# Register loads by fours, adds of the combine moved, and 30 spare identity products in the attention of a recurrence and mixture-of-experts kernel

## What was changed

It has three parts. First, SyncE, ScalarE, VectorE and TensorE load four registers from the table at once, every fourth block, where each loaded one register for every block. Second, the sums of the token tiles are dealt out anew: in the loop VectorE adds tiles 0 to 9, one add a step (tile 8 from step 114, not 113, and tile 9 from step 120), and no longer two a step from tile 8 on; after the loop it adds tiles 10, 11 and 15; TensorE sums tiles 12, 13 and 14 after the loop, in three PSUM banks, without its waits for the last block's scaled output and for the sum of tile 13; ScalarE copies these three out and stores them. The loads of tiles 14 and 15 are each cut in three, with a semaphore each. Third, TensorE's order of stages in the attention gets 30 products of the identity with the projection weights, into PSUM banks that hold nothing at the time: 5, 6, 5 and 14 of them at four places. Nobody reads their results.

```diff
--- before.py
+++ after.py
@@ -57,10 +57,13 @@
     VE = EARLY_PHASES * E
     FAR = float(1 << 22)
     RING = 6
-    PE_SUM = NT - 2
+    PE_SUMS = (12, 13, 14)
+    PE_SUM_BANKS = (4, 5, 0)
+    PIECES = 3
+    IN_PIECES = (14, 15)
     LOAD_AT = {0: 70, 1: 73, 2: 76, 3: 79, 4: 94, 5: 97, 6: 100, 7: 103, 8: 117, 9: 119, 10: 121, 11: 123}
-    ADD_AT = {0: 66, 1: 72, 2: 78, 3: 84, 4: 90, 5: 96, 6: 102, 7: 108, 8: 113, 9: 117, 10: 121, 11: 125}
-    ADD_RATE = {n: 1 if n < 8 else 2 for n in range(NT)}
+    ADD_AT = {0: 66, 1: 72, 2: 78, 3: 84, 4: 90, 5: 96, 6: 102, 7: 108, 8: 114, 9: 120}
+    QUADS = 4
 
     xt_d = x.rearrange("b (t p) d -> b p t d", p=P)
     out_d = out.rearrange("b (t p) d -> (b t) p d", p=P)
@@ -178,7 +181,6 @@
                         (2, 0): (0, 1), (2, 1): (4, 5), (3, 0): (0, 1), (3, 1): (4, 5)}
         after_loop = xs[:, :, :].rearrange("p s r -> p (s r)")
         PROD = [after_loop[:, n * SEQ:(n + 1) * SEQ] for n in range(4)]
-        SUMMED = after_loop[:, 0:D]
         scratch = [0]
 
         def table_scratch(n):
@@ -271,6 +273,7 @@
         s_y = sem("block_out")
         s_ys = [sem(f"block_scattered{i}") for i in range(NY)]
         s_cin = [sem(f"choices_loaded{i}") for i in range(NT)]
+        s_piece = {(n, q): sem(f"choice_piece{n}_{q}") for n in IN_PIECES for q in range(PIECES)}
         s_fin = sem("token_tile_summed")
         s_sump = sem("token_tile_psum")
         s_fin_act = sem("token_tile_summed_act")
@@ -376,12 +379,16 @@
 
             rows_scattered(0, EARLY_CHUNK + 1)
 
+            first_rows = [sp.alloc_register(f"first_row{q}") for q in range(QUADS)]
+
             def load_block(j, slot, taken):
 
+                if slot % QUADS == 0:
+                    sp.reg_load(first_rows, tabs[0:1, bass.ds(j, QUADS)])
                 if taken is not None:
                     sp.wait_ge(s_xtp, taken)
                     sp.wait_ge(s_meta, taken)
-                row = sp.value_load(tabs[0:1, bass.ds(j, 1)], min_val=0, max_val=E * CAP - P)
+                row = sp.snap(first_rows[slot % QUADS], min_val=0, max_val=E * CAP - P)
                 sp.dma_start(xs[:, slot, :], bucket_ap[bass.ds(row, P), :]).then_inc(s_xs[slot], 16)
 
             def load_choices(n):
@@ -390,7 +397,14 @@
                     sp.wait_ge(s_resid, B)
                 else:
                     sp.wait_ge(s_fin, n - RING + 1)
-                sp.dma_start(RINGS[:, n % RING].rearrange("p k d -> p (k d)"), choice_t[NT - 1 - n]).then_inc(s_cin[n], 16)
+                ring = RINGS[:, n % RING].rearrange("p k d -> p (k d)")
+                if n in IN_PIECES:
+                    part = TOPK * D // PIECES
+                    for q in range(PIECES):
+                        sp.dma_start(ring[:, q * part:(q + 1) * part],
+                                     choice_t[NT - 1 - n][:, q * part:(q + 1) * part]).then_inc(s_piece[n, q], 16)
+                else:
+                    sp.dma_start(ring, choice_t[NT - 1 - n]).then_inc(s_cin[n], 16)
 
             for j in range(EARLY_BLOCKS):
                 load_block(j, j % NXS, j - NXS + 1 if j >= NXS else None)
@@ -407,11 +421,12 @@
             for n in range(NT):
                 if n not in LOAD_AT:
                     load_choices(n)
-            for n in range(NT):
-                if n not in LOAD_AT and n != PE_SUM:
-                    sp.wait_ge(s_fin, n + 1 if n < PE_SUM else n)
+            by_vector = [n for n in range(NT) if n not in PE_SUMS]
+            for n in by_vector:
+                if n not in ADD_AT:
+                    sp.wait_ge(s_fin, by_vector.index(n) + 1)
                     sp.dma_start(out_d[n], resid[:, n, :]).then_inc(s_out, 16)
-            sp.wait_ge(s_out, 16 * (NT - len(LOAD_AT) - 1))
+            sp.wait_ge(s_out, 16 * (len(by_vector) - len(ADD_AT)))
 
 
         @block.gpsimd
@@ -647,13 +662,14 @@
                 act.wait_ge(s_gup, j + 1)
                 A(sg[:, r, :], PS[:, 2 + r, 0:P], ACT.Silu).then_inc(s_sg, 1)
 
-            expert = act.alloc_register("expert_of_block")
-
-            def weights(j, r):
-
-                act.reg_load(expert, tabs[0:1, bass.ds(j + P, 1)])
-                first = act.snap(expert, min_val=0, max_val=(E - 1) * EW)
-                A(ws[:, r, :], W[:, bass.ds(first, KD * 2 * P)], ACT.Copy)
+            experts_of = [act.alloc_register(f"expert_of_block{q}") for q in range(QUADS)]
+
+            def weights(j, u):
+
+                if u % QUADS == 0:
+                    act.reg_load(experts_of, tabs[0:1, bass.ds(j + P, QUADS)])
+                first = act.snap(experts_of[u % QUADS], min_val=0, max_val=(E - 1) * EW)
+                A(ws[:, u % 2, :], W[:, bass.ds(first, KD * 2 * P)], ACT.Copy)
 
             def rows_t(j, r):
 
@@ -667,7 +683,7 @@
 
             def step(s, u):
                 if not isinstance(s, int) or s < BLOCKS:
-                    weights(s, u % 2)
+                    weights(s, u)
                     rows_t(s, u % 2)
                 if not isinstance(s, int) or 1 <= s <= BLOCKS:
                     silu(s - 1, (u - 1) % 2)
@@ -688,16 +704,17 @@
             stored = 0
             for s in range(UNROLL_AT, BLOCKS + 2):
                 step(s, s)
-                if stored in ADD_AT and ADD_AT[stored] + TOPK // ADD_RATE[stored] + 1 <= s:
+                if stored in ADD_AT and ADD_AT[stored] + TOPK + 1 <= s:
                     store(stored)
                     stored += 1
-            for n in range(stored, len(LOAD_AT)):
+            for n in range(stored, len(ADD_AT)):
                 store(n)
-            act.wait_ge(s_sump, 1)
-            A(SUMMED, PS[:, 0, 0:D], ACT.Copy).then_inc(s_fin_act, 1)
-            act.wait_ge(s_fin_act, 1)
-            act.dma_start(out_d[PE_SUM], SUMMED).then_inc(s_out_act, 16)
-            act.wait_ge(s_out_act, 16 * (len(LOAD_AT) + 1))
+            for q, n in enumerate(PE_SUMS):
+                act.wait_ge(s_sump, q + 1)
+                A(resid[:, n, :], PS[:, PE_SUM_BANKS[q], 0:D], ACT.Copy).then_inc(s_fin_act, 1)
+                act.wait_ge(s_fin_act, q + 1)
+                act.dma_start(out_d[n], resid[:, n, :]).then_inc(s_out_act, 16)
+            act.wait_ge(s_out_act, 16 * (len(ADD_AT) + len(PE_SUMS)))
 
 
         @block.vector
@@ -1065,12 +1082,17 @@
             shared_out(2)
             shared_out(3)
 
-            def take_meta(j, row, slot, loads, scattered):
+            columns = [dve.alloc_register(f"pair_column{q}") for q in range(QUADS)]
+
+            def take_meta(j, u, row, slot, loads, scattered):
+
+                if u % QUADS == 0:
+                    dve.reg_load(columns, tabs[0:1, bass.ds(j + 2 * P, QUADS)])
 
                 if scattered is not None:
                     dve.wait_ge(s_ys[slot], scattered)
                 dve.wait_ge(s_xs[row], loads)
-                col = dve.value_load(tabs[0:1, bass.ds(j + 2 * P, 1)], min_val=D, max_val=D + 2 * (E - 1))
+                col = dve.snap(columns[u % QUADS], min_val=D, max_val=D + 2 * (E - 1))
                 V.tensor_copy(meta[:, slot, :], xs[:, row, bass.ds(col, 2)]).then_inc(s_meta, 1)
 
             def hidden(j, r):
@@ -1096,13 +1118,14 @@
                         loads, scattered = 16 * (j // NXS + 1), 16 * (j // NY) if j >= NY else None
                     else:
                         loads, scattered = (s - u) * (16 // NXS) + 16 * ((u - 1) // NXS + 1), (s - u) * (16 // NY) + 16 * ((u - 1) // NY)
-                    take_meta(j, (u - 1) % NXS, (u - 1) % NY, loads, scattered)
-
-            adds = {"done": 0}
+                    take_meta(j, u - 1, (u - 1) % NXS, (u - 1) % NY, loads, scattered)
 
             def add_choice(n, k):
 
-                if k == 0:
+                if n in IN_PIECES:
+                    if k % (TOPK // PIECES) == 0:
+                        dve.wait_ge(s_piece[n, k // (TOPK // PIECES)], 16)
+                elif k == 0:
                     dve.wait_ge(s_cin[n], 16)
                 c.wait()
                 ins = TT(resid[:, n, :], resid[:, n, :], RINGS[:, n % RING, k, :], AD)
@@ -1110,7 +1133,6 @@
                     ins.then_inc(s_fin, 1)
                 else:
                     c.add(ins)
-                adds["done"] += 1
 
             for s in range(LP + 1):
                 step(s, s)
@@ -1119,14 +1141,13 @@
                     step(i + u, u + 1)
             for s in range(UNROLL_AT + 1, BLOCKS + 2):
                 step(s, s)
-                for n in range(NT):
-                    if n in ADD_AT and ADD_AT[n] <= s < ADD_AT[n] + TOPK // ADD_RATE[n]:
-                        for _ in range(ADD_RATE[n]):
-                            add_choice(*divmod(adds["done"], TOPK))
-            while adds["done"] < PE_SUM * TOPK:
-                add_choice(*divmod(adds["done"], TOPK))
-            for k in range(TOPK):
-                add_choice(NT - 1, k)
+                for n in ADD_AT:
+                    if ADD_AT[n] <= s < ADD_AT[n] + TOPK:
```

(68 more changed lines are left out.)

## The computation

```python
# attention
xh = x @ W_in + b_in
gate_x = sigmoid(block_diag(xh, W_gx, b_gx)); gate_a = sigmoid(block_diag(xh, W_ga, b_ga))
a = exp(complex(-8 * gate_a * softplus(a_real), a_imag * gate_a))
h = linear_scan(a, sqrt(1 - a**2) * complex(xr, xi) * gate_x)
x = x + concat(h.real, h.imag) @ W_out + b_out
# experts
scores = sigmoid(xf @ gate_w.T)            # xf: layer norm of x, 2048 x 256
idx = top_k(scores within the best 4 of 8 groups, 6)
w = scores[idx] / sum(scores[idx]) * 2.5
y[t] = sum over the 6 chosen e of w[t, e] * (silu(xf[t] @ w11[e].T) * (xf[t] @ w33[e].T)) @ w22[e].T
x = x + y + silu(xf @ sw1.T) * (xf @ sw3.T) @ sw2.T
```

## The kernel as it stood

| | us |
|---|---|
| median of 3 runs | 445.75 |
| lowest and highest | 442.43 and 446.56 |
| the profiled execution | 444.99 |
| its span in the trace | 442.9 |
| TensorE busy, in the span | 373.2 (84%) |
| VectorE busy | 296.6 (67%) |
| ScalarE busy | 261.6 (59%) |
| GpSimd busy | 229.5 (52%) |

### One profiled run, no edit

How to read it: one execution, slowest core, us unless ns; L and a number is a source line. 1 busy time by engine, 2 the same in 40 slices (tenths; PEclk the granted TensorE clock), 3 DMA queues, 4 the chain that set the end, 5 groups by cost and what they waited for, 6 DMA issues and landing times.

```text
span 442.9 us, 9449 instructions
## 1 busy us (share of the span) xinstructions
PE 373.2 (84%) x2120; PEld 301.4 (68%) x2121; DVE 296.6 (67%) x1017; ACT 261.6 (59%) x585; POOL 229.5 (52%) x242
## 2 busy tenths in 40 slices
PE   2777696974987489998999999999899979996944
PEld 1544354763665365555899999999799869996933
DVE  3668698999988926862455555555467747774882
ACT  2679887767585233111777776777567747772710
POOL 2000000761877777777777666666456645662550
PEclk9898968595699886999999999999999989996986
DMA  7990000130334999537576666666888688878815
GB/s 249 404 345 2 0 0 1 60 119 0 120 121 144 428 416 393 194 126 234 184 228 212 190 188 195 190 195 189 257 272 280 192 281 257 272 196 273 277 54 182
DMA packets 41852, 87.72 MB, mean 198 GB/s; under 512 B 7204, under 2 KB 32295, under 8 KB 41296
## 3 DMA queue, kind: packets, MB, share of 16 engines
q1 hardware_dynamic: 28384, 54.77, 38.2%
q0 software_dynamic: 10704, 30.07, 18.5%
q10 hardware_dynamic: 2720, 2.40, 1.6%
HBM read 49.81 MB, written 39.71 MB: 202 GB/s over the span
## 4 chain that ended last, share of the span: by engine, by line
PE 52%; DVE 18%; ACT 9%; DMA 9%; issue 7%; ACTq 2%; DVEq 1%; SPq 1%; POOL 1%; POOLq 0%
PE PS L1348 19%; PE PS L1355 9%; PE PS L1236 6%; DMA payload_and_xn_t<-choice_rows 5%; PE PS L1340 5%; PE PS L1214 4%; PE PS L1287 3%; DMA resid<-in_x 2%; PE PS L1168 2%; DVE st L713 1%; ACTq L654 1%; ACT payload_and_xn_t L586 1%; ACT L636 1%; DVEq L1073 1%; PE PS L1381 1%
## 5 line engine op out<-in xcount | busy, mean ns | idle before, releaser
L454 POOL DMA_INDIRECT bucket_rows<-payload_and_xn_t,dest x96 | 100.6, 1048 | 116.3 <-DVE dest L916 88.3
L1348 PE MATMUL PS<-block_rows_t,block_gate_up_weights 128*128 128x128 f32 x1016 | 138.2, 281 | 0.3 <-ACT block_rows_t L661 0.2
L1348 PEld LDWEIGHTS PS<-block_rows_t,block_gate_up_weights 128*128 128x128 f32 x1016 | 127.0, 197 | 1.3 <-ACT block_rows_t L661 1.1
L656 ACT ACTIVATE block_gate_up_weights<-expert_weights 128x512 f32 x127 | 80.2, 631 | 35.8 <-issue 30.9
L1355 PE MATMUL PS<-expert_weights,block_hidden_t 128*128 x254 | 78.7, 392 | 9.3 <-DVE block_hidden_t L1079 9.3
L470 POOL DMA_INDIRECT choice_rows<-block_out_s,block_meta x64 | 63.7, 995 | 44.0 <-issue 25.0
L661 ACT ACTIVATE block_rows_t<-PS 128x256 f32<-128x256 f32 x127 | 46.5, 366 | 18.2 <-PE PS L1340 18.2
L1074 DVE COPY block_meta<-block_rows_s 128x2 f32 x127 | 23.0, 181 | 47.1 <-issue 46.9
L1079 DVE TENSOR_TENSOR block_hidden_t<-block_silu_t,PS 128x128 f32<-128x128 f32 x127 | 36.4, 286 | 25.3 <-ACT block_silu_t L648 22.5
L1340 PE MATMUL PS<-ident,block_rows_s 128*128 128x128 f32 x254 | 49.7, 278 | 1.4 <-DVE resid L957 1.3
L1108 DVE TENSOR_TENSOR resid<-resid,payload_and_xn_t 128x256 f32<-128x256 f32 x90 | 38.1, 424 | 15.5 <-DMA payload_and_xn_t<-choice_rows 14.3
(11 more groups left out here) (212 smaller groups left out, 504.5 us busy)
## 6 DMA issues: line engine op xcount, KB each, us to landing
block_rows_s<-bucket_rows SPq DMA_DIRECT2D x127, 160.0 KB
payload_and_xn_t<-choice_rows SPq DMA_DIRECT2D x16, 768.0 KB, 5.8
bucket_rows<-pad_rows SPq DMA_DIRECT2D x1, 5120.0 KB, 26.3
expert_weights<-in_experts SPq DMA_DIRECT2D x1, 4224.0 KB, 14.0
expert_weights<-in_experts SPq DMA_DIRECT2D x1, 3456.0 KB
expert_weights<-in_experts SPq DMA_DIRECT2D x1, 2688.0 KB, 18.3
resid<-in_x SPq DMA_DIRECT2D x4, 512.0 KB, 9.3
expert_weights<-in_experts SPq DMA_DIRECT2D x1, 1920.0 KB, 15.1
```

Of the source, the lines that this page charges most:

```text
L454: nc.gpsimd.indirect_dma_start(out=bucket_ap[:, :], out_offset=bass.IndirectOffsetOnAxis(ap=dest[:, t, k:k + 1], axis=0), in_=PAY[:, t, :] ...
L656: A(ws[:, r, :], W[:, bass.ds(first, KD * 2 * P)], ACT.Copy)
L1348: ins = mm(PS[:, 2 + r, g * P:(g + 1) * P], ws[:, r, (2 * k + g) * P:(2 * k + g + 1) * P], xT[:, r, k * P:(k + 1) * P], start=(k == 0), st ...
```

## Timing with the edit

The kernel now needs 3.9% less time.

| | before | after |
|---|---|---|
| median of 10 runs, us | 444.62 | 427.60 |
| lowest to highest, us | 441.17 to 446.56 | 422.66 to 430.51 |
| ratio, 95% interval | | 0.9607 [0.9558, 0.9655] |
| the profiled execution, us | 444.99 | 430.53 |
| its span, us | 442.9 | 428.4 |

The kernel became 17 us faster, where 6.5 us were forecast. The profiled execution after the change is one of its slowest, so its differences from before add up to 14.5 us and not to 17.

What follows compares the result with a forecast made beforehand. The prediction took TensorE to bound the steady loop; gains of 1.5 (tile 8), 1 (last blocks), 2 (tail) and 2 us (spare products) summed to 6.5 us, from 445.75 to 439.2 us, with a range of 433.5 to 443.5 us.

Steps and rivals of the forecast that it cites:

- the loads by fours counted as nothing: Steady block loop: four-register loads shorten only what hides behind TensorE, the bound at 1.55 us a block; counted as 0 us.
- the others stay: Block loop: of TensorE's four waits for VectorE, 9.3 us in all, only the one at tile 8 was to shrink.
- Tile 8 a step later: Block loop: adding tile 8 one step later takes up to 1.5 us off one of TensorE's waits for VectorE.
- VectorE holds the last blocks back less: Last blocks of the loop: one add a step, none in the last steps, so VectorE delays them less; 1 us.
- The tail in thirds: After the loop: loads in thirds leave a third of the adds at the last landing; 2 us off the end.
- The spare products: Attention: six products ahead keep TensorE's clock up, winning 2.7 us; with the other three places, counted as 2 us.
- The strongest way to the other side: Attention and tail: spare products delay a stage, thirds move slower; end about 2 us later, 448 us; chance of slower 0.04.

## Afterwards

### Why the prediction was right about the direction and wrong about the size

The prediction was 6.5 us, to 439.2 us with 433.5 as its lower end; measured were 17.0 us, to 427.6 us (ratio 0.9607 [0.9558, 0.9655]).

**The main cause: the token tiles arrived in time for their adds.** In the second half of the block loop VectorE adds tiles of result rows that SyncE loads back. With a register load for every block, SyncE issued the first of these loads 1.50 us after the gate_up products of block 64; with loads by fours, 0.31 us after. VectorE had been standing at the first add of three tiles, 9.9 us in all, TensorE behind it, and TensorE's clock fell after each such wait. With the loads by fours put into the kernel before and nothing else changed, it took 432.93 us (ratio 0.9777 [0.9705, 0.9848]), and the loop was 13.3 us shorter, of the 14.1 us in the changed kernel. At the second and third tile the issue was only 0.5 and 0.7 us earlier, and the transfer was shorter too, by 1.4 and 0.7 us; it is shorter in each kernel where SyncE loads by fours, and why stays open. That the cause is the arrival against the add, and not the cost of the register loads, is shown by the kernel before with single loads and only the adds later, by three steps for most tiles: 432.37 us (0.9814 [0.9757, 0.9871]), the loop 14.9 us shorter, with VectorE's 48.8 us of idle time at the register loads untouched and the first tile load issued as late as before (1.48 us). By their ratios the three parts alone bring 2.2% (the loads), 1.2% (the adds moved) and 0.6% (the spare products), and 3.9% together.

**The step that failed: the loads by fours counted as nothing.** The prediction said that TensorE is the bound of the loop and that the loads by fours shorten only what hides behind it. That holds for the steady loop: 1.545 us a block before and after. It was carried over to the three places where TensorE was not the bound. There the profile showed a DMA as the releaser of VectorE's wait, and a DMA has an issue time, which SyncE's own register loads put off: with the loads by fours on SyncE alone the kernel took 437.46 us (0.9894 [0.9814, 0.9974]), the loop 8.7 us shorter. The wait was taken as given ("the others stay") and only its end for tile 8 was asked about.

**The waits were also priced too low.** TensorE's four waits for VectorE, 9.3 us in all, 8.6 of them at the three tiles, leave out the blocks at the lower clock behind each wait. What the blocks there took over the pace of 1.545 us a block was 15.6 us. The granted clock, before, in the six microseconds from 360 on, in which a wait of 3.00 us ends (the columns are the stretch, its length, busy us and count of PE, PEld, DVE, ACT and POOL, then clock, DMA share and GB/s):

```profile
360.00:366.00 6.00, 4.67 (x25) 4.30 (x26) 3.41 (x13) 1.56 (x4) 1.97 (x2) 0.72 0.82 276
```

and after the change, behind the wait of 1.07 us at the same block:

```profile
356.00:362.00 6.00, 6.00 (x49) 5.67 (x48) 4.51 (x17) 3.75 (x11) 4.08 (x4) 1.00 0.86 289
```

These are shares of the upper of the two levels, 2.4 GHz; a mean of 0.72 is a mix of it and 1.2 GHz. The Trainium skill, "TensorE: Matmul & The Clock Gate", section "What's actually happening", says that the lower level is the default and that activity releases it. The two stretches agree: 0.72 at the end of 3.00 us without work, 1.00 behind 1.07 us.

**Tile 8 a step later, 1.5 us.** Right mechanism, wrong size: with the adds moved alone, what the blocks there took over the pace fell from 7.0 to 1.9 us. TensorE's wait fell from 3.42 to 1.63 us, and the clock stayed up behind it. In two kernels with this part of the code unchanged the same place took 7.0 and 5.4 us, so by estimate some 3.5 to 5 us are due to the step. The loop was 6.0 us shorter, but 2.0 of them came at the first of the three places, which this part does not touch. And the gain overlaps with that of the loads, on top of which it brings the loop 0.4 us (196.8 us from block 1 to 126 with the loads alone, 196.4 us with both).

**VectorE holds the last blocks back less, 1 us.** TensorE's wait for VectorE in the last block fell from 0.76 to 0.34 us, and the loads of tiles 14 and 15 were issued 7.1 us after the last gate_up before and 7.5 us after it in the changed kernel. Nothing of the 1 us reached the end: from the last gate_up to the end are 19.6 us before and 19.5 us after.

**The tail in thirds, 2 us.** The whole tail, with the term above, became 0.1 us shorter. The sum supposed that the thirds land one after another within the time of the whole. The whole of tile 14 had landed 4.4 us after its issue; its last third landed 5.6 us after the first issue. VectorE began on tile 15's first third 7.0 us after the first issue of the six loads, where the whole tile 15 had been there after 6.7 us. So the sum of tile 14 ended 2.7 us sooner after the issue, but that of tile 15, counted as 1.8 us sooner, ended 0.5 us later and was the last. No run took the thirds alone. The part as a whole did bring something once the loads were by fours: with the loads by fours alone the tail took 20.7 us, 1.2 us more than in the changed kernel.

**The spare products, 2 us.** The prediction won 2.7 us if the six products ahead of the gate products at 58 us kept the clock up. They did not: those took 6.23 us, as against 6.33. Five others kept the clock up at another place (5.14 to 3.67 us at 36 us), which the chain that ended last did not pass through. The size came out near all the same: with the spare products alone 442.02 us, ratio 0.9939 [0.9880, 0.9998], and taking them out of the changed kernel gave 0.9733 [0.9673, 0.9793] in place of 0.9607. That is 0.6% to 1.3%, some 3 to 5.5 us; the medians of the last two, 429.80 and 427.60 us on different chips, differ by 2.2 us. Where in the attention it is won stays open: in the two profiled executions with them and the six without them the first gate_up of the loop starts at 211.6 and 211.8 us, and at 210.8 to 213.3 us.

The strongest way to the other side was an end 2 us later, by spare products that don't hold the clock and delay a stage, and by thirds that are slower than whole loads. Both were seen in the traces: with the spare products the 16 matmuls from 88 us on ended 1.6 us later than before, and the last third of tile 14 landed 5.6 us after the first issue, where the whole had taken 4.4. Neither reached the end: the first gate_up of the loop came no later (211.8 us, 212.0 before), and the tail was no longer.

### What to carry to other kernels

When an engine waits for a DMA, ask what set the time of its issue: a register load or an address computation on the issuing sequencer, or on an engine whose progress it waits for, delays a transfer even where that engine is never the bound. Price a wait of TensorE with the blocks behind it that run at the lower clock, since a wait that becomes short enough gives back both: here, in the loop, the clock stayed up behind waits of up to 1.79 us and fell at those of 2.15 us and more. Before changing four engines' code, move the consumer's step in the schedule: here that one line, with single register loads, took 432.37 us (0.9814), where the loads by fours alone took 432.93 us (0.9777). And before a gain at one place is believed from one profile, see how much that place varies between kernels that are alike there: up to 2.4 us here.

### What the runs showed of the hardware that was not expected

- A register load from SBUF takes nearly the same time for four registers as for one, 13% more at most: medians of 307 ns (four) and 328 ns (one) on SyncE, 346 and 307 ns on VectorE, 316 and 304 ns on ScalarE. With a load for each block SyncE also spent 152 ns on computing with the value, 44 ns without.
- Waits of TensorE of 1.00 and 1.07 us in a loop that is else full left the clock at 1.00 (so did a wait of 1.73 us with the loads by fours alone, and waits of 1.79 and 1.63 us with the adds moved alone); the six or seven microseconds in which waits of 2.15, 3.00 and 3.42 us ended had a mean of 0.72, 0.72 and 0.53.
- Two loads of 768 KB cut into thirds ended later, not earlier: the first tile 5.6 us after its first issue, whole 4.4 us; the second 8.3 us after it, whole 6.6 us.
- The same load of 768 KB in the loop (that of tile 4) landed 6.7 to 7.0 us after its issue in the traces with a register load for every block on SyncE, and 4.7 to 5.3 us in those with loads by fours there.
- With the spare products alone, TensorE that came 3.3 us earlier to its gate products (81.16, not 84.46) waited 3.31 us for VectorE and then did its next 16 matmuls in 6.62 us, where it had taken 3.62 us: what the spare work won at one place the clock took back at the next.
